# A layered 2D network kernel: scan folds from block transposes with matmul fillers, spline lanes copied inside SBUF by chunk pairs, earlier mode weights and shorter wave bursts

## The diff under test

- Spline layer: no copy of x in device memory. The lanes are copied from the images in SBUF, two chunks at a time (2 MB), into two buffers of a pair each; the sync queue issues two of the four lanes, GpSimd's queue the other two. The first pair is fetched in the norm. The intermediate `YS` is dropped, `X` is written in its place.
- Forward transform of layer 1: pieces 0 and 1 of the mode weights are fetched at its start and no longer after its folds, with pieces and `SPEC_T` at other places of the arena. Those of layer 3 are fetched in the scan.
- Scan: TensorE's transposes and ScalarE's copies of their results go. VectorE makes 32x32 block transposes of 128x256 (`turn`) in even rows; TensorE folds a group in two halves of four matmuls (`fold`), each half in one go beside one row, four rows apart. In the other rows TensorE makes two bf16 matmuls whose result nobody reads (`busy(2)`), and some fp32 ones in the norm before the scan.
- Inverse transforms: a pair of waves is made in two bursts of half the channels each, at two chunks, and copied out later.

```diff
@@ -135,10 +134,10 @@
 
         c_loaded, c_cleared, const_chain = S("consts_loaded"), S("blocks_cleared"), S("const_chain")
         knot_loads = [(knot, grid.rearrange("(a k) -> a k", a=1).broadcast_to([P, KNOTS]))]
-        const_loads = [(group[:, :], c_group), (dw_halves[:, :], c_dw_halves),
-                       (dw[:, :], c_dw[0]), (fh[:, :], c_fh1), (gh[:, :], c_gh[0])]
+        const_loads = [(group[:, :], c_group), (dw_halves[:, :], c_dw_halves[0]),
+                       (dw[:, :], c_dw), (fh[:, :], c_fh1), (gh[:, :], c_gh[0])]
         block_loads, tap_loads = [], []
-        layer3_loads = [(dw[:, :], c_dw[1]), (fh[:, :], c_fh3), (gh[:, :], c_gh[1])]
+        layer3_loads = [(dw_halves[:, :], c_dw_halves[1]), (fh[:, :], c_fh3), (gh[:, :], c_gh[1])]
...
@@ -266,15 +265,8 @@
 
         SC = 512
         NSC = 2 * HW // SC
-        KEPT = 4
-        U4 = [ARENA[:, k * 4 * SC:(k + 1) * 4 * SC] for k in range(3)]
-        SQ = [ARENA[:, 6144 + k * 4 * SC:6144 + (k + 1) * 4 * SC] for k in range(4)]
-        YS = [ARENA[:, 15360 + k * SC:15360 + (k + 1) * SC] for k in range(2)]
-
-        def keep(eng, k):
-
-            eng.dma_start(turned_x[:, k * KEPT * SC:(k + 1) * KEPT * SC],
-                          X[:, k * KEPT * SC:(k + 1) * KEPT * SC]).then_inc(S(f"kept_{k % 4}"), 16)
+        PAIR = [ARENA[:, k * 8 * SC:(k + 1) * 8 * SC] for k in range(2)]
+        SQ = [ARENA[:, 8192 + k * 4 * SC:8192 + (k + 1) * 4 * SC] for k in range(4)]
 
         def load_images():
...
@@ -312,9 +304,6 @@
 
                             eng.wait_ge(copied, n - LS + 1)
                         eng.dma_start(slot.rearrange("p (n f) -> p n f", f=P), x_v[n]).then_inc(done, 16)
-                    for k in range(3):
-                        eng.wait_ge(copied, (k + 1) * KEPT)
-                        keep(eng, k)
 
...
@@ -358,13 +347,13 @@
                         measure()
 
 
-        STATS3 = ARENA[:, 4096:4096 + 4 * NCH * 6]
+        STATS3 = vms[:, 0:4 * NCH * 6]
         AC = 8
         MODE_K = {1: 32, 3: 16}
         MODE_A = {1: 32, 3: 16}
 
         KP = 16
-        PIECE = [ARENA[:, at:at + 4 * KP * C] for at in (0, 2048, 9216, 4096, 6144)]
+        PIECE = [ARENA[:, at:at + 4 * KP * C] for at in (4096, 6144, 9216, 0, 2048)]
         PARTS_K = {layer: MODE_K[layer] // KP for layer in (1, 3)}
...
@@ -466,7 +455,12 @@
                 @block.sync
                 def _(eng):
                     if layer == 0:
-                        spline_fetch(eng, range(3))
+                        spline_fetch(eng, range(1), 0)
+
+                @block.gpsimd
+                def _(eng):
+                    if layer == 0:
+                        spline_fetch(eng, range(1), 1)
 
                 @block.vector
                 def _(eng):
@@ -480,33 +474,34 @@
...
                 def _(eng):
-                    for n in range(2):
-                        norm_tensor(eng, layer, sums, n)
+                    def busy(times):
+                        if layer == 2:
+                            for _ in range(times):
+                                eng.matmul(PS[:, 6, :], ident[:, :], X[:, 0:512], start=True, stop=True)
+
+                    busy(6)
+                    norm_tensor(eng, layer, sums, 0)
+                    busy(1)
+                    norm_tensor(eng, layer, sums, 1)
+                    busy(4)
 
                 @block.scalar
                 def _(eng):
                     norm_scalar(eng, layer)
 
-        def spline_fetch(eng, chunks):
-
-            spread = [S(f"spread_{k}") for k in range(3)]
-            kept = [S(f"kept_{k}") for k in range(4)]
-            for i in chunks:
-                k = i // KEPT
-                if i % KEPT == 0:
-                    eng.wait_ge(kept[k % 4], (k // 4 + 1) * 16)
-                if i >= 3:
-                    eng.wait_ge(S("clamped"), (i - 2) * 3)
-                src = turned_x[:, i * SC:(i + 1) * SC].rearrange("(q c) n -> c q n", c=C)
-                for rows in range(0, P, C):
-                    eng.dma_start(U4[i % 3][rows:rows + C, :].rearrange("c (q n) -> c q n", q=Q), src)\
-                       .then_inc(spread[i % 3], 16)
-                if i % KEPT == 0 and k + 3 < NSC // KEPT:
-                    keep(eng, k + 3)
+        def spline_fetch(eng, pairs, queue):
+
+            for k in pairs:
+                if k >= 2:
+                    eng.wait_ge(S("clamped"), (k - 1) * 6)
+                for q in range(Q):
+                    for lane in range(2 * queue, 2 * queue + 2):
+                        eng.dma_start(PAIR[k % 2][lane * C:(lane + 1) * C, q * 2 * SC:(q + 1) * 2 * SC],
+                                      X[q * C:(q + 1) * C, k * 2 * SC:(k + 1) * 2 * SC])\
+                           .then_inc(S(f"spread_{queue}_{k % 2}"), 16)
 
         def spline_layer():
 
-            spread = [S(f"spread_{k}") for k in range(3)]
             clamped, squared, accumulated = S("clamped"), S("squared"), S("accumulated")
             weighed, x_summed = S("x_weighed"), S("x_summed")
 
...
+                @block.gpsimd
+                def _(eng):
+                    spline_fetch(eng, range(1, NSC // 2), 1)
 
                 @block.vector
                 def _(eng):
                     def clamp(i, d):
                         n = i * 3 + d
-                        if d == 0:
-                            eng.wait_ge(spread[i % 3], (i // 3 + 1) * 64)
+                        k = i // 2
+                        if d == 0 and i % 2 == 0:
+                            for queue in range(2):
+                                eng.wait_ge(S(f"spread_{queue}_{k % 2}"), (k // 2 + 1) * 128)
+                        u = PAIR[k % 2].rearrange("p (q s n) -> p s q n", q=Q, s=2)[:, i % 2]
                         if n >= 4:
                             eng.wait_ge(accumulated, n - 3)
                         at = image(i) * 9
-                        eng.tensor_scalar(SQ[n % 4], U4[i % 3], ktab[:, at + d:at + d + 1],
+                        eng.tensor_scalar(SQ[n % 4].rearrange("p (q n) -> p q n", q=Q), u, ktab[:, at + d:at + d + 1],
                                           ktab[:, at + 3 + d:at + 4 + d], ALU.max, ALU.min).then_inc(clamped, 1)
 
                     def weigh(i):
                         e = image(i)
                         eng.wait_ge(accumulated, (i + 1) * 3)
-                        eng.scalar_tensor_tensor(YS[i % 2], PS[:, i % 4 * 2, :], plus_a[:, e:e + 1], X[:, chunk(i)],
+                        eng.scalar_tensor_tensor(X[:, chunk(i)], PS[:, i % 4 * 2, :], plus_a[:, e:e + 1], X[:, chunk(i)],
                                                  ALU.add, ALU.mult).then_inc(weighed, 1)
 
                     def finish(i):
                         e = image(i)
                         eng.wait_ge(weighed, i + 1)
                         eng.scalar_tensor_tensor(X[:, chunk(i)], PS[:, i % 4 * 2 + 1, :], plus_b[:, e:e + 1],
-                                                 YS[i % 2], ALU.add, ALU.add).then_inc(x_summed, 1)
+                                                 X[:, chunk(i)], ALU.add, ALU.add).then_inc(x_summed, 1)
 
                     for i in range(NSC + 2):
                         if i < NSC:
...
@@ -586,7 +588,7 @@
 
 
         TURN = [ARENA[:, k * 2048:(k + 1) * 2048] for k in range(2)]
-        SPEC_T = ARENA[:, 4096:8192]
+        SPEC_T = ARENA[:, 0:4096]
         V1S = ARENA[:, 8192:12288]
         VM = ARENA[0:64, 12288:16384]
         WM = ARENA[64:96, 12288:16384]
@@ -643,7 +645,6 @@
                 def _(eng):
                     if layer == 1:
 
-                        eng.wait_ge(fold, NG)
                         fetch_weights(eng, layer, 0)
                         fetch_weights(eng, layer, 1)
                         eng.wait_ge(vturn, 8)
@@ -651,9 +652,6 @@
                         eng.wait_ge(hfold, 2)
                         fetch_weights(eng, layer, 3)
                         fetch_weights(eng, layer, 4)
-                    else:
-                        fetch_weights(eng, layer, 0)
-                        fetch_weights(eng, layer, 1)
 
                 @block.gpsimd
                 def _(eng):
@@ -663,6 +661,7 @@
                     eng.wait_ge(vturn, (before + 1) * 8)
                     eng.memset(STAGE_B, 0.0)
                     if layer == 3:
+                        eng.wait_ge(S("norm_chain_3"), 2)
                         eng.memset(vms[:, :], 0.0)
 
                 @block.vector
@@ -979,7 +978,7 @@
 
                 s, m = divmod(n, PER_SEGMENT)
                 w = (s + 1) * WAVES + m // EVERY
-                return (w, w + 1) if s + 1 < SEGMENTS and m % (2 * EVERY) == 0 else ()
+                return (w - w % 2, w - w % 2 + 1) if s + 1 < SEGMENTS and m % (2 * EVERY) in (0, 2) else ()
 
             def next_wave_out(n, places):
...
@@ -1090,12 +1089,12 @@
                                                  x[:, group * 4 + jj, half * P:(half + 1) * P], ident[:, :])
```

(134 more changed lines are left out.)

## The program it belongs to

```python
x = x + L0(_gn(x))   # per channel B-spline: einsum('...ck,ck->...c', spline_bases(x, grid, 3), W)
x = x + L1(_gn(x))   # DCT over W, rfft over H, 32x32 low modes mixed by complex R, inverse, + x @ W.T + b, relu
x = x + L2(_gn(x))   # scan over the 256 rows of H:
#   def step(carry, row):
#       r = relu(conv_row(row + carry) + b)      # 5 taps along W, 32 to 32 channels
#       return r, r
x = x + L3(_gn(x))   # rfftn over H and W, 16x16 low modes mixed by a complex kernel, irfftn, + x @ conv_w + conv_b, gelu
```

## Where the time went without the edit

| | |
|---|---|
| median of three runs | 1200.03 us (1199.14 to 1201.26) |
| the profiled execution | 1197.59 us; span of its slowest core 1195.8 us |
| busy, share of the span | PE 86%, ACT 72%, DVE 71%, PEld 45%, POOL 30% |
| moved by DMA | 130.78 MB, mean 109 GB/s |
| L567 ACT, square of 128x2048 | x192, mean 1989 ns, idle before 11.0 us in all |
| L581 PE, spline matmul passes | x3072, busy 361.2 us, idle before 16.2 us in all |
| L678 DVE, block transpose of 128x512 in the forward transform of layer 1 | mean 686 ns |
| L293 POOL, issue of one DMA | 0.50 to 0.55 us |

### One profiled run, no edit

How to read it: one execution, slowest core, us unless ns; L and a number is a source line. 1 busy time by engine, 2 the same in 40 slices (tenths; PEclk the granted TensorE clock), 3 DMA queues, 4 the chain that set the end, 5 groups by cost and what they waited for, 6 DMA issues and landing times. The chain is left out here.

```text
span 1195.8 us, 23552 instructions; the slowest of 8 cores (1190.6 to 1195.8 us)
## 1 busy us (share of the span) xinstructions
PE 1024.6 (86%) x9620; PEld 537.9 (45%) x9620; DVE 852.0 (71%) x1450; ACT 863.6 (72%) x1006; POOL 360.5 (30%) x384
## 2 busy tenths in 40 slices
PE   5739999999999999944788388999999999579997
PEld 4522222222222226644554265666666655456665
DVE  5878999999899998945778724444444444699996
ACT  4649999999999995531999335555555554379897
POOL 4000000000000000001979134444444444199894
PEclk8869999999999999965889659999999999779999
DMA  8999999999999840062000000000000000113334
GB/s 247 272 287 239 230 234 236 227 236 232 227 239 202 186 112 1 4 213 72 7 1 1 17 0 1 1 1 1 1 1 1 1 1 1 73 37 125 115 142 150
DMA packets 66460, 130.78 MB, mean 109 GB/s; under 512 B 9984, under 2 KB 10624, under 8 KB 64048
## 3 DMA queue, kind: packets, MB, share of 16 engines
q1 hardware_dynamic: 65520, 128.67, 41.6%
q0 software_dynamic: 832, 0.59, 0.2%
HBM read 95.68 MB, written 33.55 MB: 108 GB/s over the span
## 5 line engine op out<-in xcount | busy, mean ns | idle before, releaser
L581 PE MATMUL ps<-arena,w_taps 128*32 128x512 f32 x3072 | 361.2, 600 | 16.2 <-ACT arena L567 12.3
L567 ACT ACTIVATE arena<-arena,spline_knots 128x2048 f32<-128x2048 f32 x192 | 364.0, 1989 | 11.0 <-DVE arena L533 11.0
L533 DVE TENSOR_SCALAR arena<-arena,spline_knots 128x2048 f32<-128x2048 f32 x192 | 257.2, 1342 | 38.8 <-PE ps L581 29.3
L1326 DVE SCALAR_TENSOR_TENSOR arena<-ps,small,arena 128x128 f32<-128x128 f32 (+1 forms) x256 | 90.1, 352 | 197.9 <-PE ps L1460 197.3
L1460 PE MATMUL ps<-arena,w_taps 128*128 128x130 f32 (+1 forms) x1024 | 192.4, 313 | 28.4 <-DVE arena L1326 28.4
L581 PEld LDWEIGHTS ps<-arena,w_taps 128*32 128x32 f32 x3072 | 85.3, 109 | 291.4 <-issue 170.5
L1394 POOL TENSOR_TENSOR images<-images,arena 64x256 f32<-64x256 f32 (+1 forms) x192 | 133.5, 695 | 218.4 <-ACT arena L1355 208.4
L1460 PEld LDWEIGHTS ps<-arena,w_taps 128*128 128x128 f32 x1024 | 141.5, 200 | 95.0 <-DVE arena L1326 95.0
L1029 POOL COPY arena<-images 64x512 f32<-64x512 f32 x128 | 165.6, 1339 | 23.3 <-PE ps L1128 22.7
L664 POOL MEMSET arena<- 128x1024 f32 x2 | 1.9, 951 | 503.0 <-PE ps L752 503.0
L1128 PE MATMUL ps<-arena 128*64 128x256 f32 x1024 | 138.2, 407 | 13.0 <-ACT arena L1139 10.8
(11 more groups left out here) (175 smaller groups left out, 1117.3 us busy)
## 6 DMA issues: line engine op xcount, KB each, us to landing
arena<-turned_x SPq DMA_DIRECT2D x256, 256.0 KB, 6.3
arena<-in_x SPq DMA_DIRECT2D x64, 256.0 KB, 6.4
turned_x<-images SPq DMA_DIRECT2D x16, 1024.0 KB, 10.0
out<-arena SPq DMA_DIRECT2D x64, 256.0 KB, 2.0
arena<-in_r_pack SPq DMA_DIRECT2D x8, 1024.0 KB, 8.0
arena<-in_k_pack SPq DMA_DIRECT2D x2, 1024.0 KB, 7.1
w_taps<-in_w SPq DMA_DIRECT2D x40, 4.0 KB, 1.7
w_forward<-in_c_dw POOLq DMA_DIRECT2D x1, 128.0 KB, 4.3
```

The source lines that it names most:

```text
L533: eng.tensor_scalar(SQ[n % 4], U4[i % 3], ktab[:, at + d:at + d + 1], ktab[:, at + 3 + d:at + 4 + d], ALU.max, ALU.min).then_inc(clamped, 1)
L567: eng.activation(SQ[n % 4], SQ[n % 4], ACT.Square, bias=ktab[:, at + 6 + d:at + 7 + d]).then_inc(squared, 1)
L581: last = eng.matmul(PS[q * C:(q + 1) * C, i % 4 * 2 + part, :], diag[:, at:at + C], SQ[n % 4][:, q * SC:(q + 1) * SC], start=(d == 0), sto ...
L1326: eng.scalar_tensor_tensor(v, product((h - 1) % H), bias_neg2[:, :], z, ALU.max, ALU.add)\
```

## On the chip

Run time went down by 2.3%.

The changed kernel takes 1171.4 us (median of five runs, 1168.42 to 1175.32) against 1200.03 us for the kernel before: a ratio of 0.9772, 95% interval 0.9757 to 0.9787, or 28 us less. The prediction had 1160 us, between 1138 and 1186. A ratio is taken from runs in which neither die (four cores) lagged behind the other at a lower clock, so it can differ a little from the ratio of the medians.

What follows compares the result with a forecast made beforehand. The scan's recurrence row (vector update, two tap matmuls, update) sets its time; ScalarE and TensorE pace the spline layer beyond its start. 1200 - 28 + 6 - 7 - 8 - 3 + 2 = 1162; predicted 1160 us, between 1138 and 1186.

Steps and rivals of the forecast that it cites:

- Rows at full clock: Scan: 233 rows in 301 us would take 273 at 1.16 to 1.18 us each, minus 28; about 30 fold rows, plus 6.
- the 0.28 us of the late rows: Scan before: a row with a fold takes 1.43 us, the next 1.16; two fold passes holding TensorE 0.65 us cause it.
- that room: Scan row: TensorE has 0.45 us free (1.16 less 0.71), into which two bf16 fillers of an estimated 0.35 us fit.
- The first 20 rows: Scan start: 33 us at clock 0.50; fillers in norm and from row 0 raise it after a few rows, minus 7.
- The tail: End of the scan: it gets 8 transposes, plus 2 us.
- Start of the spline layer: Spline layer: it starts without the trip through memory, minus 8 us; lower traffic beyond the start gives nothing.
- The step that failed: Spline layer start: the first two clamp groups' DMA waits, 3.25 and 4.71 us, were the basis for minus 8.
- The way to slower: Spline layer: pair copies take 13.5 us, not 12; 31 pairs lose about 47 us, giving 1209 us; chance of slower 0.09.
- Early mode weights: Mode weights of the forward transforms, fetched earlier: minus 3 us.
- Wave bursts: Inverse transforms, wave pairs made in two bursts: a cost of nothing to 2 us, not in the sum.

## Review

### Why the prediction was right in sum, and where its terms were not

The main cause of the measured 28 us is the scan, which fell from 337.3 to 307.4 us between the same marks, mean of eight cores. It comes in three parts, the rows at full clock, the first 20 rows and the tail.

- **Rows at full clock: minus 18 us.** Before, in four of sixteen rows, two transposes, a fold and the tap matmuls shared TensorE, and such a row took 1.44 us and not 1.16. With the turning on VectorE, where a transpose of 0.43 us fits into a gap of 0.8 us, and a whole half fold in one go, 16 rows fell from 20.00 to 18.77 us; over 235 rows that is 18 us. The prediction had minus 22 (minus 28 for rows at 1.16 to 1.18 us, plus 6 for 30 rows with folds). Its row time was right: 1.173 us on average. Two sizes were off. It counted 233 rows in the 301 us from 715 to 1016 us, but the last row was at 1008.6 us, so the row before was 1.25 us and not 1.29. And a row with a half fold is late by 0.05 us, not 0.2: its eight passes of 256 columns, in four strips of the array's columns, take 0.64 us together, while the two passes of one fold, both for the same columns, had taken 0.65 us. So the four strips worked at the same time. The Trainium skill ("TensorEngine Tiling (Array Packing)", "Key Properties") has matmuls on separate tiles of the array run at the same time; this trace agrees.
- **A reading that the prediction had wrong without harm.** It laid the 0.28 us of the late rows on the fold. With the folds only moved to rows without transposes the kernel before took 6 us less (ratio 0.9948, 0.9929 to 0.9967), and a row with nothing but a fold was late by 0.06 us. The two transposes and the fold had kept TensorE from the next tap matmuls for 0.88 us; by the starts of its matmuls a row of 1.16 us leaves room for some 0.5 to 0.6. The prediction had that room as 0.45 us (1.16 less the 0.71 for which the taps are busy) and two fillers as 0.35 us; they measured 0.49, and the rows still took 1.16 us.
- **The first 20 rows: minus 10 us, for which the norm pays 4.8.** The prediction had minus 7 for both, and 5 were measured. It expected fillers to raise the clock within the first rows. In fact the norm's fp32 fillers had raised it before row 0, and rows 0 to 19 took 1.16 us each and not 1.67. But they stand ahead of the norm's own matmul on TensorE: VectorE waited 5.37 us for it. The prediction had no term for that. The kernel before with nothing but the fillers added (those in the norm and beside the first 16 rows) took 4 us less (0.9966, 0.9950 to 0.9981).
- **The tail: minus 1.8 us** from the last row to the next norm (10.4 to 8.6 us, mean of eight cores), where plus 2 was forecast for eight more transposes on VectorE. TensorE's last transposes and folds, with ScalarE's copies between them, had run up to 1 us before that norm, and were gone as well. Moving the folds alone had taken 1.4 us off the tail.

That the scan came out so near the forecast is in part luck: the rows gave 4 us less than forecast and the start 2 less, and the tail 4 more. How the 18 us divide between the turning on VectorE and the folds on separate strips was not tried apart; moving the folds to other rows brought 5 us of them by itself.

What the prediction did not say, though its outcome hung on it: it counted on the fillers to raise the clock, not to keep it up, and without those beside the rows the change would have lost. With the fillers beside the rows left out, and all else of the change in place, the kernel took 1299 us. TensorE's tap matmuls are then busy for about 0.7 of each 1.16 us; the granted clock fell to 0.50 after 5 to 26 rows, and rows took 1.68 us. So TensorE's old transposes and folds had held the clock by the way, as the kernel before kept it up from row 20 on without fillers (one core lost it once more, for one row).

Of the terms outside the scan:

- **Start of the spline layer: minus 8 forecast, minus 3.6 measured** (431.5 to 427.9 us; with the old layer put back the kernel took 1176.8 us, 4.3 us more by the ratios). The step that failed took VectorE's two waits for DMA, 3.25 and 4.71 us, as the loss. The first wait stayed at 3.04 us, as the first pair of chunks lands some 11 us after the norm begins, just as the first chunk did. And ScalarE paces that layer: its idle time was 11.0 us and is 8.0, and only those 3 us are given back.
- **The way to slower did not happen.** It was that copies between SBUF partitions into two buffers, half of them issued by GpSimd, would land late and make the kernel take 1209 us. Two buffers and GpSimd's queue were enough: ScalarE's one wait in the layer is the first. GpSimd needed 906 ns for each issue there, against some 0.5 us in the load, and still waited 113.8 us for free buffers.
- **Early mode weights: minus 3 forecast.** The stage of layer 1 gave 2.0 us, within what its cores differ. With the weights at their old place it took 60.0 to 60.9 us in three kernels, with them fetched early 58.0 to 58.5 us in four and 61.5 in a fifth. That of layer 3 took 0.7 us more. This stays open; no run undid it.
- **Wave bursts: nothing to 2 us of cost forecast, about 3 measured.** With the old bursts put back the inverse transform of layer 3 took 146.8 us and not 149.4, and that of layer 1 0.6 us less; the kernel took 1169.3 us. The times by themselves leave this open, as the intervals of 0.9741 and 0.9772 overlap.

Scan and norm together had minus 27 (minus 28, plus 6, minus 7, plus 2) and measured minus 25; the rest had minus 11 and measured minus 2, as means of the eight cores. These terms add up to 1162 us; the forecast of 1160 is 2 us below its own sum, with no term for it. The mistakes outside the scan make up most of the difference to 1171.

### To carry to other kernels

Before work is taken off TensorE, ask what that work did for its clock: here a gain of 28 us would have been a loss of almost 100 us without matmuls whose result nobody reads, and the bf16 ones that kept the clock up did not bring it up, which fp32 ones in the norm did. Warming fillers ahead of a matmul that a chain waits for cost the chain their time, here 4.8 us; putting them behind it is the next thing to try, and was not tried here. And price a wait at the engine that paces the stage: two waits for DMA cost VectorE 8 us, and all that the change gave back was 3 us of ScalarE's idle time.

### What was not expected of the hardware

- With the norm's fp32 fillers left out, a TensorE that the profile shows busy for 35.00 of 35.00 us (it models the ends of matmuls) stayed at clock 0.50 for 38 to 86 rows, while its work was the tap matmuls, pad matmuls, bf16 fillers of 64x390 and now and then a fold; on all cores it rose two rows after the second half of a fold. With the fillers beside the rows left out, it rose again only two rows after half a fold, the first or the second. In the kernel before it rose at row 19 or 20, soon after TensorE's fp32 transposes had begun beside row 16. With twelve fp32 passes of 128x512 ahead, in 7.84 us, it had risen. The Trainium skill ("TensorE: Matmul & The Clock Gate", "What's actually happening") lets the gate follow how busy the engine has been of late. The run without the norm's fillers differs from that as far as a profile can tell: it shows the engine busy throughout, and the clock stayed low. The measurement decides here; which property of these matmuls matters was not tried apart.
- The same bf16 fillers, beside every row without a fold, were enough to hold the clock at 1.00 for the whole scan. Without them it fell, although in the 8 us before it first fell TensorE was on no core idle for more than 0.45 us at a time.
